# Splitting six weight pieces in the shared MLP instead of in the stage before it

## The edit

The number of pieces split in the middle stage becomes zero. `MID0` stays 30, `BASE0` becomes 30 instead of 36, and `BASE_H` spreads 24 pieces instead of 18 over the same halves 0 to 26, so pieces are at most one per half, in runs of up to eight halves without a gap, where there were runs of two. The loops over `MID_CHUNKS` on SyncE and ScalarE run empty, and GpSimd makes the six square roots of that stage by a loop of their own.

```diff
-        FRONT_CHUNKS, MID_CHUNKS = NSEG - 2, NSEG - 2
+        FRONT_CHUNKS, MID_CHUNKS = NSEG - 2, 0
...
-            for s in range(MID_CHUNKS):
-                split_low(MID0 + s, s % 2, hi_rdy, hi_count(MID0 + s))
-                rsqrt2(s + 2, s % 2)
+            for s in range(2, NSEG):
+                rsqrt2(s, s % 2)
             for c in range(BASE0, CHUNKS):
                 split_low(c, c % 2, hi_rdy, hi_count(c))
```

## The program it belongs to

```python
x = x + xattn(layernorm(x), ctx)           # 16 heads, segments of 256 / 512 tokens
xt = layernorm(x).reshape(-1, 256)
out = swiglu(xt, base_wgu, base_wd)        # shared MLP, inner width 704
topw, topi = top_k(softmax(xt @ gate_w), 2)   # then topw / sum(topw)
for e in range(8):
    out = out + cw[:, e:e+1] * swiglu(xt, exp_wgu[e], exp_wd[e])
x = x + out

def swiglu(x, wgu, wd):
    gu = x @ wgu
    return (silu(gu[:, :704]) * gu[:, 704:]) @ wd
```

## Baseline

| what | before |
|---|---|
| median of 3 runs | 692.8 us (691.39 to 695.79) |
| profiled execution: time, span | 692.42 us, 689.7 us |
| granted TensorE clock, mean of the span | 0.977 |
| busy: PE, VectorE, ScalarE, GpSimd | 621.9, 376.0, 318.9, 253.1 us |
| stage between attention and shared MLP | about 236 to 280 us of the span |
| shared MLP | about 280 to 397 us of the span |

### Its profile

How to read it: one execution, slowest core, us unless ns; L and a number is a source line. 1 busy time by engine, 2 the same in 40 slices (tenths; PEclk the granted TensorE clock), 3 DMA queues, 4 the chain that set the end, 5 groups by cost and what they waited for, 6 DMA issues and landing times.

```text
span 689.7 us, 14601 instructions
## 1 busy us (share of the span) xinstructions
PE 621.9 (90%) x4061; PEld 578.1 (84%) x4062; DVE 376.0 (55%) x860; ACT 318.9 (46%) x853; POOL 253.1 (37%) x212
## 2 busy tenths in 40 slices
PE   1999679999999844998999999999999999999993
PEld 1888568888888732888999999999999999999992
DVE  4664456787777556388998443333333333333331
ACT  1554668898898322553333333333333333333331
POOL 6465234344432445242322403343333333424321
PEclk9999799999999989999999999999999999999997
DMA  7799998999997797556565326764555583721212
GB/s 235 263 290 283 233 344 259 251 275 241 269 266 226 236 407 264 191 195 227 186 209 165 133 85 234 265 200 144 175 152 151 176 280 62 274 38 30 46 16 23
DMA packets 73827, 137.95 MB, mean 200 GB/s; under 512 B 8673, under 2 KB 44257, under 8 KB 73793
## 3 DMA queue, kind: packets, MB, share of 16 engines
q1 hardware_dynamic: 63520, 125.72, 56.1%
q0 software_dynamic: 7488, 10.23, 8.7%
q10 hardware_dynamic: 2784, 1.59, 0.9%
HBM read 82.46 MB, written 55.05 MB: 199 GB/s over the span
## 4 chain that ended last, share of the span: by engine, by line
PE 75%; DVE 8%; DMA 5%; SPq 4%; issue 4%; ACT 2%; ACTq 1%; POOL 0%; DVEq 0%; POOLq 0%
PE bank L944 11%; PE bank L1031 10%; PE bank L1032 9%; PE bank L1033 9%; PE bank L1059 5%; PE bank L933 5%; PE bank L1062 5%; PE bank L1043 5%; PE bank L1061 4%; PE bank L893 4%; PE bank L924 3%; PE bank L874 2%; DMA xn_tab<-xn 2%; SPq L383 2%; DMA k_st<-qk_tab 1%
## 5 line engine op out<-in xcount | busy, mean ns | idle before, releaser
L553 POOL TENSOR_TENSOR hl<-raw,hl 128x768 fp32r<-128x768 f32 x54 | 98.8, 1830 | 197.1 <-ACT hl L711 146.9
L1526 DVE TENSOR_TENSOR act<-sg,bank 128x384 f32<-128x384 f32 x110 | 57.2, 520 | 172.9 <-PE bank L1033 152.2
L789 ACT ACTIVATE sg<-bank 128x384 f32<-128x384 f32 x110 | 51.1, 464 | 170.7 <-PE bank L1033 170.6
L645 POOL DMA_INDIRECT out<-ye,toki x39 | 61.8, 1585 | 164.2 <-ACT ye L810 120.2
L1059 PE MATMUL bank<-ring,act_h 128*128 (+1 forms) x330 | 102.3, 310 | 5.2 <-DVE y_s L1551 3.9
L1031 PE MATMUL bank<-ring,xjh 128*128 x312 | 104.1, 334 | 3.1 <-issue 3.0
L1033 PE MATMUL bank<-ring,xjh 128*128 x312 | 100.7, 323 | 0.0
L1032 PE MATMUL bank<-ring,xjl 128*128 x312 | 100.7, 323 | 0.0
L944 PE MATMUL bank<-pT,vpad 128*128 128x256 f32 x384 | 91.8, 383 | 0.0
L730 ACT ACTIVATE prob<-bank,nmax 128x256 f32<-128x256 f32 x192 | 88.7, 485 | 6.5 <-DVE nmax L1288 5.2
L1062 PE MATMUL bank<-ring,act_l 128*128 (+1 forms) x330 | 90.6, 282 | 0.0
(11 more groups left out here) (170 smaller groups left out, 1158.6 us busy)
## 6 DMA issues: line engine op xcount, KB each, us to landing
split_tab<-hl SPq DMA_DIRECT2D x36, 704.0 KB, 4.3
ring<-split_tab SPq DMA_DIRECT2D x36, 704.0 KB, 6.8
raw<-L_ffn_exp_wgu SPq DMA_DIRECT2D x32, 352.0 KB, 4.5
split_tab<-hl SPq DMA_DIRECT2D x9, 768.0 KB, 3.9
ring<-split_tab SPq DMA_DIRECT2D x9, 768.0 KB, 10.3
q_st<-qk_tab SPq DMA_DIRECT2D x48, 128.0 KB, 3.8
k_st<-qk_tab SPq DMA_DIRECT2D x96, 64.0 KB, 3.8
ring<-split_tab SPq DMA_DIRECT2D x9, 640.0 KB, 11.3
```

What stands on the lines that cost most here:

```text
L553: pool.tensor_tensor(hl[r][:, 1, :], raw[r][:, :], hl[r][:, 0, :].bitcast(F32), ALU.subtract).then_inc(lo_rdy, 1)
L645: pool.indirect_dma_start(out[:, :], bass.IndirectOffsetOnAxis(toki[:, t:t + 1], 0), ye[t % DEEP][:, :], None, compute_op=ALU.add).then_in ...
```

## Forecast, written ahead of the run

The prediction took TensorE to bound the shared MLP, and a VectorE, TensorE and ScalarE chain the middle stage. Sum: 692.8 - 0.5 + 2 + 1.5 = 695.8 us, 80% between 691.5 and 701.5 us.

## Timing with the edit

New time over old: 1.0068, so slower.

| what | before | with the change |
|---|---|---|
| median | 693.5 us (691.38 to 695.79, 8 runs) | 698.41 us (696.22 to 702.7, 8 runs) |
| ratio to before | 1 | 1.0068, 95% interval 1.0046 to 1.0090 |
| profiled execution: time, span | 692.42, 689.7 us | 697.36, 695.6 us |
| granted TensorE clock, mean of the span | 0.977 | 0.968 |

The kernel is slower by 0.68% (4.7 us of 693.5; the medians differ by 4.9 us), clear of its noise, and within the range that was given.

The account below looks back on a forecast made before the run.

Parts of the forecast that it names:

- The middle stage gives back 0.5 us, at most 1.5: Stage between attention and shared MLP: taking out six pieces, mostly done while ScalarE waits, gains about 0.5 us, at most 1.5.
- Two buffers for 24 pieces cost 2 us: Shared MLP: ScalarE waits for raw pieces ahead of its Silu; TensorE's half-tile lead absorbs most, leaving 2 us lost.
- 7.6 us counted: Shared MLP, buffer cycle for two pieces: 0.84 us ScalarE, 1.85 GpSimd, about 0.5 issue, 4.4 until the next raw piece lands.
- an undisturbed tile of 6.52 us: Shared MLP: time of a tile of two halves, bound by TensorE, where nothing disturbs it (287.70 to 294.22).
- The case of 704 us: Shared MLP: nothing absorbed, 11 tiles with two pieces each lose about 12 us; slower by over 1%, chance 0.16.
- the 1.1 us per tile: Shared MLP: about 1.1 us by which the two-piece buffer cycle exceeds a tile, in runs of eight pieces without a gap.
- GpSimd holds up VectorE, 1.5 us among the one-hots: Shared MLP one-hots: three more collisions in which a GpSimd piece holds up a VectorE operation cost some 1.5 us.

## Looking back

### Why the prediction was right, and which terms were mis-sized

The prediction was a small loss, 695.8 us with a range of 691.5 to 701.5 us, and the kernel took 698.41 us, 0.68% longer than before. The main cause of the loss is that GpSimd's subtraction of a weight piece, 1.84 us, now falls into the half H = 11 of the shared MLP and holds up VectorE there: an operation on 128 x 8 numbers took 1.72 us instead of 0.17, the residual behind it came late, TensorE stood still for 2.07 us, and its granted clock fell behind that gap. Tile 6 took 10.36 us instead of 7.21. With that one piece split in H = 17 instead, and two buffers as in the change, tile 6 took 7.74 us, the shared MLP 123.27 instead of 125.89 us, and the kernel 696.93 us, an interval that overlaps the change's; with a third buffer in both kernels the same move took the median from 698.24 to 695.15 us, clear of noise. With the piece left in H = 11, a third buffer, and GpSimd's subtraction cut to 32 of 768 columns, the small operation took 0.17 us again and tile 6 6.96 us.

**The middle stage gives back 0.5 us, at most 1.5.** No gain shows: from the first residual to the first Silu of the shared MLP it took 44.08 us before and 44.74 us with the change, and 44.52 to 45.62 us in the later runs that left it nearly as the change has it. That fits the reading that the pieces were not on its path. Its stall for a store, behind the load of a weight set, was 1.45 us before, 2.25 us with the change and 0.30 to 2.28 us in those later runs; single executions vary too much to exclude a gain of 0.5 us.

**Two buffers for 24 pieces cost 2 us.** The mechanism was right, its price too high. The cycle was judged well: in the first halves two pieces took 7.7 to 8.0 us (ScalarE's part began at 292.03 and two pieces later at 299.77, or at 296.08 and 304.12), against 7.6 us counted. ScalarE did wait for raw pieces, 12.8 us in eight places. But tiles 0 to 4, where 11.9 us of these waits fall, took 35.33 us before and after, 7.07 us a tile: the prediction set the cycle against an undisturbed tile of 6.52 us, while the tiles before the change were already longer. How much of the waits TensorE's lead absorbs is not shown apart, as five stretched operations of VectorE fell into these tiles before and one does with the change, at their very end, and only the net is seen. A third buffer, with all waits for raw gone, brought tile 5 from 9.19 back to 8.24 us, at 0.35 us more in tiles 0 to 4, and the time with it, 698.24 us, can't be told from that of the change. The term is 0.95 us at most; with two buffers and the piece of H = 11 moved, tile 5 took 8.47 us, 0.23 us more than before. That such waits aren't always harmless shows where the buffers were held back by a small DMA more per piece: ScalarE then waited 69.4 us, and although GpSimd did almost nothing, the kernel took 714.78 us. The case of 704 us, in which the 1.1 us per tile is not absorbed, did not come; it counted 11 tiles with two pieces, and `BASE_H` gives ten.

**GpSimd holds up VectorE, 1.5 us among the one-hots.** The mechanism and the count were right, the price per collision too high, and a second place was missed. Of the operations of VectorE that took between 1 and 1.9 us, ten were one-hots with the change and seven before, so three more as forecast. They cost little: tiles 7 to 12 lost 0.60 us. In the routing ahead of the one-hots such operations even fell from seven to three, but one of the three stands in the half H = 11, in a long chain in front of a residual that TensorE waits for, and it cost 3.15 us together with the clock. The step that went wrong is that the prediction looked at how many halves had a piece, and not at which halves newly had one, H = 11 among them.

The Trainium skill, SBUF — State Buffer, section "Who interferes with whom", says that VectorE and GpSimd share one pair of ports, held for a whole instruction by whichever was issued first, and that a copy or a `tensor_scalar` in a two-port mode, or a `tensor_tensor` with both inputs in SBUF, can be caught by it, but not an instruction with at most one input in SBUF outside those modes. The traces agree: with the change the stretched operation of tile 6, begun 0.14 us after GpSimd's, ends with it (328.05 and 328.03 us), and the residual at 329.71 us, which has one input in PSUM, took its usual 0.42 us beside a subtraction that began at 329.55 us.

**TensorE's clock.** It was no term of the sum. With the change it stood at 0.50 of full speed, its lower level of 1.2 GHz, in 332 to 334 us, behind the gap of 2.07 us. Behind gaps of 2.06 and 2.08 us in two executions with a third buffer, tile 6 took 8.86 us at a granted clock of 1.00 and 10.42 us at 0.89 (in 325 to 340 us), so the fall to the lower level costs about 1.56 us, an estimate from this one pair, and it comes in some executions only. By that measure about half of tile 6's 3.15 us is of this kind.

The sum of the parts is 0.66 + 0.95 + 3.15 + 0.60 = 5.36 us for the profiled executions, against a difference of 4.9 us of the medians (698.41 - 693.5). The forecast terms came out as +0.7 instead of -0.5, 0.95 instead of 2, and 3.75 instead of 1.5 us; the last two errors, of opposite sign, hid each other in part. That the time fell within the range owes something to this: the loss was forecast as 3.0 us, and two thirds of it came from a place that the prediction did not name.

What stays open: with a third buffer and the piece moved, the kernel took 695.15 us, still 0.26% (0.07 to 0.44) above before. In the profiled executions 1.0 us of that is in tiles 7 to 12, where one piece more than with the change lies among the one-hots, and 0.3 us in tiles 0 to 4; the middle stage varies by as much as the rest, and was not settled. What two buffers cost where GpSimd holds nobody up was not measured: the run that was meant to show it made ScalarE wait five times as long as with the change.

### What to carry to other kernels

When work moves between stages, look up for each new place which engine it will hold up there and what that engine has in front of the bottleneck's next need; an even spread may put some of it into the worst slot. Waits that strike the eye on an engine with a lead (here 12.8 us on ScalarE) may cost little, while one blocked small operation ahead of a residual may cost its whole length. A gap of TensorE may be paid twice, as idle time and as a lower clock behind it.

### What the runs showed of the hardware that was not expected

- Cutting GpSimd's 24 subtractions to 32 columns (most of the low parts left out), with three buffers, brought the kernel from 698.22 to 684.87 us, 1.1% below the kernel before. In the shared MLP tiles 7 to 12 took 46.36 us instead of 51.24: the subtractions beside the one-hots cost about 0.8 us a tile. The shared MLP took 7.56 us less than before the change, so the kernel before pays for them as well.
- The granted clock may fall behind a gap of 2.07 us and may not behind one of 2.06 us (0.89 and 1.00 in the same stretch); with the change a gap of 2.39 us, nine microseconds earlier, was followed by no fall, the granted clock in 310 to 325 us being 1.00.
- A DMA of 256 bytes that was waited for took 1.9 to 5.2 us in the shared MLP (1.91 and 3.82 us for the first two, from its issue to that of the store behind it), mostly as long as the 3.8 us (median to landing) of a store of 704 KB there with the change.
